# Folding expert weights by an accumulating DMA instead of matmuls, and attention products moved into the slot loop

### Which function is being tuned?

```python
def attn(x, Wq, Wk, Wv):                    # x: 16 x 256 x 128, 16 heads of 8
    q, k, v = per-head products of x with Wq, Wk, Wv
    scores = einsum('cthd,cthd->cth', q, k) / sqrt(128)
    probs = softmax(scores, axis=0)
    return (probs[..., None] * v.sum(axis=1)[:, None]).reshape(16, 256, 128)

def ffn(x, ...):
    scores = softmax(x @ gate_w + gate_b)   # 16 experts, top 2
    y = sum over the two experts e of cw[e] * ((silu(x@w1[e]+b1[e]) * (x@w3[e]+b3[e])) @ w2[e] + b2[e])
    z = (silu(x @ sw1 + sb1) * (x @ sw3 + sb3)) @ sw2 + sb2
    return y + z

xn = layernorm(x)
return x + attn(xn, ...) + ffn(xn, ...)
```

### Which lines change?

The fold leaves TensorE. A small load brings the first weight row (`wneg`), GpSimd negates it, SyncE stores it to DRAM and loads it from there into all 128 partitions of `w13`; then a DMA of GpSimd's queue, issued ahead of the 64 scatters, adds the weights onto it (`accum_op`). The host rotates the weights by one row. `high` and `split` read `w13` in SBUF instead of PSUM, and the first `high` waits for the accumulating DMA. `fold`, its constants, its semaphore and the pacing by it are gone.

Attention shares stay in SBUF (`pr`), and the product goes to SBUF (`ap`). Groups 0 to 3 are attended to where they were; chunks 8 to 15 in slots 2 to 17 of the loop, product and sum in turn. TensorE's slot 2 waits for the scores (`s_pr`) and no longer for the attention (`s_ax`).

Ahead of the dense pairs: logits of groups 2 and 3 stand before `early(1)` on TensorE, the copies of groups 2 and 3 before `early(0)` and `deviation(3)` before `early(1)` on ScalarE, and the last statistics before `invert(2)` on VectorE.

```diff
@@ SyncE
-            for g in range(3):
+            for g in range(2):
                 load_x(g)
+            sp.dma_start(wneg[:], d["w13"][WP:P, :].rearrange("a (p w) -> (a p) w", p=P)).then_inc(l_wn, 16)
+            load_x(2)
             sp.dma_start(kc[:], d["kc"]).then_inc(l_kc, 16)
...
             sp.dma_start(braw[:], d["biases"]).then_inc(l_b, 16)
+            sp.wait_ge(k_wn, 1)
+            sp.dma_start(wdram.rearrange("a (p w) -> (a p) w", p=P), wneg[:]).then_inc(d_wn, 16)
             sp.wait_ge(k_fz, 2)
...
-            sp.dma_start(w13, d["w13"]).then_inc(l_w13, 16)
+            sp.wait_ge(d_wn, 16)
+            sp.dma_start(w13, wdram.to_broadcast([P, NBIAS])).then_inc(d_wb, 16)
             sp.dma_start(w2, d["w2"]).then_inc(l_w2, 16)
...
-            sp.wait_ge(s_w, KEPT)
+            sp.wait_ge(s_wh, KEPT)
+            sp.wait_ge(s_wl, KEPT)
@@ GpSimd
             pool.memset(XR[:, :, P:P + 1], 1.0)
+            pool.wait_ge(l_wn, 16)
+            pool.tensor_scalar(wneg[:], wneg[:], -1.0, None, ALU.mult).then_inc(k_wn, 1)
             pool.wait_ge(l_kc, 16)
...
                 ins.then_inc(s_xp, 1)
+
+            pool.wait_ge(d_wb, 16)
+            pool.dma_start(w13, d["w13"], accum_op=ALU.add, max_dma_last_dim=NBIAS).then_inc(d_wa, 16)
             ch.sync()
...
-                            if n in PACE_W:
-                                pool.wait_ge(s_w, PACE_W[n])
@@ VectorE
-            invert(2)
-            stats(7)
+            stats(7)
+            invert(2)
...
+            def attend_product(g, k):
+                c = g * 2 + k
+                prv = pr[:, c, :]...to_broadcast([P, 2, H, D])
+                vbv = Vb[:, c:c + 1, :]...to_broadcast([P, 2, H, D])
+                return dve.tensor_tensor(ap[:, k, :]..., prv, vbv, ALU.mult)
...
+            def attend_late(n):
+                c = CFRONT + n // 2
+                if n % 2 == 0:
+                    if c >= CFRONT + 2:
+                        dve.wait_ge(s_ax, c - 1)
+                    attend_product(c // 2, c % 2).then_inc(s_at, 1)
+                else:
+                    dve.wait_ge(s_at, c + 1)
+                    dve.wait_ge(s_za, c // 2 + 1)
+                    v = X[:, c * CL:(c + 1) * CL, :].rearrange("p t e -> p (t e)")
+                    dve.tensor_tensor(v, ap[:, c % 2, :], v, ALU.add).then_inc(s_ax, 1)
...
             def split(q):
                 dve.wait_ge(s_wh, q + 1)
-                dve.tensor_tensor(w13l[0:WP, cols], PS[0:WP, 5, 0:WQ], w13h[0:WP, cols].bitcast(F32), ALU.subtract)
+                dve.tensor_tensor(w13l[0:WP, cols], w13[0:WP, cols], w13h[0:WP, cols].bitcast(F32), ALU.subtract)
...
-            attend(4, True)
...
-            attend(5, True)
...
-            attend(6, False)
...
             def dense_six():
-                attend(7, False)
                 add_z(6)
...
                 run(j)
+                if 2 <= j < 2 + 2 * (C - CFRONT):
+                    attend_late(j - 2)
@@ ScalarE
             def high(q):
-                act.wait_ge(s_w, q + 1)
-                act.activation(w13h[0:WP, q * WQ:(q + 1) * WQ], PS[0:WP, 5, 0:WQ], ACT.Copy)
+                if q == 0:
+                    act.wait_ge(d_wa, 16)
+                act.activation(w13h[0:WP, cols], w13[0:WP, cols], ACT.Copy)
...
             deviation(1)
-            early(0)
             copies(2)
             copies(3)
             deviation(2)
+            early(0)
+            deviation(3)
             early(1)
-            deviation(3)
@@ TensorE
-            def fold(q):
...
-                pe.matmul(PS[:, 5, 0:WQ], kc[:, K_FOLD:K_FOLD + P], w13[:, q * WQ:(q + 1) * WQ],
-                          start=True, stop=True).then_inc(s_w, 1)
...
-            early(1)
             logits(2)
             logits(3)
+            early(1)
...
-            fold(0)            # and fold(1) to fold(10) further down
...
                     if j == 2:
-                        pe.wait_ge(s_ax, NG)
+                        pe.wait_ge(s_pr, NG)
@@ host
-        "w13": w13.transpose(1, 0, 2).reshape(P, NE * F2),
+        "w13": np.roll(w13.transpose(1, 0, 2).reshape(P, NE * F2), -1, axis=0),
```

More of the change, by code:

```diff
@@ L64 @@
 LOOPED = 60
+CFRONT = 8
 NW = 11
@@ L73 @@
 PACE_Y = {12: 1, 17: 2, 22: 3, 28: 4, 29: 5, 34: 6, 35: 7, 37: 8}
-PACE_W = {21: 1, 24: 2, 26: 3, 31: 4, 40: 5, 44: 6, 50: 7, 53: 8, 57: 9, 60: 10}
 PACE_Z = {10: 1, 16: 2, 39: 4, 46: 5, 52: 6}
@@ L88 @@
 K_PAD = K_TOK2 + NT
-K_FOLD = K_PAD + NZ
-K_RND = K_FOLD + P
+K_RND = K_PAD + NZ
 K_STEP = K_RND + LV * NE
@@ L141, in build @@
         bdram = nc.dram_tensor("bdram", (2, NBIAS), F32).ap()
+        wdram = nc.dram_tensor("wdram", (1, NBIAS), F32).ap()
         kc = sb("kc", [P, KW])
@@ L170, in build @@
         braw = sb("braw", [P, NBIAS // P])
+        wneg = sb("wneg", [P, NBIAS // P])
         bhi = sb("bhi", [P, NBIAS // P], F32R)
@@ L180, in build @@
         pr = sb("pr", [P, C, 2 * H])
+        ap = sd[:].rearrange("p (k c) r -> p k (c r)", k=2)
         alt = sb("alt", [P, NT, 2])
@@ L228, in build @@
         l_x = [sem(f"l_x{g}") for g in range(NG)]
-        l_kc, l_ws, l_sw, l_s2, l_w13, l_w2, l_b = (sem(n) for n in ("l_kc", "l_ws", "l_sw", "l_s2", "l_w13", "l_w2", "l_b"))
+        l_kc, l_ws, l_sw, l_s2, l_w2, l_b = (sem(n) for n in ("l_kc", "l_ws", "l_sw", "l_s2", "l_w2", "l_b"))
         cd, ca, cp = sem("cd"), sem("ca"), sem("cp")
@@ L250, in build @@
         p_gate = sem("p_gate")
-        s_w, s_wh, s_wl = sem("s_w"), sem("s_wh"), sem("s_wl")
+        s_wh, s_wl = sem("s_wh"), sem("s_wl")
+        l_wn, k_wn, d_wn, d_wb, d_wa = (sem(n) for n in ("l_wn", "k_wn", "d_wn", "d_wb", "d_wa"))
         s_f1, s_f2 = sem("s_f1"), sem("s_f2")
@@ L635, in add_z @@
                 dve.tensor_tensor(v, PS[:, 5 if g < 2 else 4, :], v, ALU.add).then_inc(s_za, 1)
[L637 to L649, removed]
-                v = X[:, g * GT:(g + 1) * GT, :].rearrange("p t e -> p (t e)")
-                dve.tensor_tensor(v, PS[:, 7, :], v, ALU.add).then_inc(s_ax, 1)
-                dve.wait_ge(s_ax, g + 1)
+            def attend_product(g, k):
+                c = g * 2 + k
+                prv = pr[:, c, :].rearrange("p (b h) -> p b h", b=2).rearrange(
+                    "p b (h a) -> p b h a", a=1).to_broadcast([P, 2, H, D])
+                vbv = Vb[:, c:c + 1, :].rearrange("p a (h e) -> p a h e", h=H).to_broadcast([P, 2, H, D])
+                return dve.tensor_tensor(ap[:, k, :].rearrange("p (b h e) -> p b h e", b=2, h=H), prv, vbv, ALU.mult)
@@ new lines, in attend @@
+            def attend(g):
+                attend_product(g, 0)
+                attend_product(g, 1).then_inc(s_at, 2)
+                dve.wait_ge(s_at, 2 * g + 2)
+                dve.wait_ge(s_za, g + 1)
+                v = X[:, g * GT:(g + 1) * GT, :].rearrange("p t e -> p (t e)")
+                dve.tensor_tensor(v, ap[:].rearrange("p k w -> p (k w)"), v, ALU.add).then_inc(s_ax, 2)
+                dve.wait_ge(s_ax, 2 * g + 2)
+            def attend_late(n):
[9 more added lines that the diff above has]
+                    dve.tensor_tensor(v, ap[:, c % 2, :], v, ALU.add).then_inc(s_ax, 1)
@@ L671, in split @@
                 cols = slice(q * WQ, (q + 1) * WQ)
-                dve.tensor_tensor(w13l[0:WP, cols], PS[0:WP, 5, 0:WQ], w13h[0:WP, cols].bitcast(F32), ALU.subtract).then_inc(s_wl, 1)
+                dve.tensor_tensor(w13l[0:WP, cols], w13[0:WP, cols], w13h[0:WP, cols].bitcast(F32), ALU.subtract).then_inc(s_wl, 1)
             def shift_scores():
@@ L686, in shares @@
                 ch.sync(dve.reciprocal(mxa[:], mxa[:]))
-                ch.sync(dve.tensor_tensor(PS[:, 6, :].rearrange("p (c r) -> p c r", c=C), pr[:],
+                ch.sync(dve.tensor_tensor(pr[:], pr[:],
                                           mxa[:].rearrange("p (a r) -> p a r", a=1).to_broadcast([P, C, 2 * H]), ALU.mult))
@@ L742, in _ @@
             add_z(4)
-            attend(0, True)
+            attend(0)
             gated_up(5, 2)
-            attend(1, True)
+            attend(1)
             split(6)
             gated_up(6, 0)
-            attend(2, True)
-            attend(3, True)
+            attend(2)
+            attend(3)
             split(7)
             gated_up(6, 1)
-            attend(4, True)
             gated_up(6, 2)
@@ L756, in _ @@
             gated_up(7, 0)
-            attend(5, True)
             gated_up(7, 1)
             split(9)
-            dve.wait_ge(s_w, RAW)
+            dve.wait_ge(s_wh, RAW)
             dve.memset(Wk[64:96, UN * P:(UN + 4) * P], 1.0).then_inc(k_r1, 1)
             gated_up(7, 2)
-            attend(6, False)
             split(10)
@@ L859, in high @@
             def high(q):
-                act.wait_ge(s_w, q + 1)
-                act.activation(w13h[0:WP, q * WQ:(q + 1) * WQ], PS[0:WP, 5, 0:WQ], ACT.Copy).then_inc(s_wh, 1)
+                if q == 0:
+                    act.wait_ge(d_wa, 16)
+                cols = slice(q * WQ, (q + 1) * WQ)
```

(14 more changed lines are left out.)

### What did one profiled run look like?

One profiled execution on the slowest core, in us unless ns is written; L12 is line 12 of the kernel. 1 busy time (PEld: TensorE's weight loads), 2 busy tenths in 40 slices (PEclk: granted clock), 3 DMA queues, 4 the chain that ended last, 5 costly groups with the idle time before them and its releaser, 6 DMA issues.

```text
span 219.7 us, 4875 instructions
## 1 busy us (share of the span) xinstructions
PE 209.1 (95%) x1311; PEld 167.1 (76%) x1311; DVE 177.3 (81%) x507; ACT 118.0 (54%) x337; POOL 152.2 (69%) x171
## 2 busy tenths in 40 slices
PE   7899989999999999999799999999999999999990
PEld 6665569675468865645689999999999998899950
DVE  5999895889897998899567777777777778798884
ACT  2329798412402283244166666766766766676711
POOL 8216557777777777777737777777777777577772
PEclk9969996999999999999999999999999999999999
DMA  6999941121244755111103343434343467848878
GB/s 185 341 355 425 244 118 61 54 70 54 76 149 143 275 152 138 54 55 69 55 27 103 103 115 106 117 102 127 91 120 113 115 188 220 282 119 245 256 228 274
DMA packets 27580, 33.61 MB, mean 153 GB/s; under 512 B 4818, under 2 KB 23506, under 8 KB 27202
## 3 DMA queue, kind: packets, MB, share of 16 engines
q1 hardware_dynamic: 22436, 22.89, 35.6%
q0 software_dynamic: 4576, 9.91, 12.8%
q10 hardware_dynamic: 544, 0.52, 0.7%
HBM read 18.97 MB, written 14.33 MB: 152 GB/s over the span
## 4 chain that ended last, share of the span: by engine, by line
PE 49%; issue 21%; POOL 9%; DVE 8%; DMA 7%; ACT 3%; SPq 2%; POOLq 0%
PE PS L1049 10%; POOL ydram L456 9%; PE PS L1016 6%; PE PS L1017 6%; PE PS L1180 4%; PE PS L1201 4%; PE PS L1026 3%; PE PS L1004 3%; PE PS L985 3%; DMA kc<-in_kc 3%; PE PS L1035 2%; PE PS L1036 2%; DMA ydram<-fw 2%; DMA fw<-xslot 2%; PE PS L973 1%
## 5 line engine op out<-in xcount | busy, mean ns | idle before, releaser
L456 POOL DMA_INDIRECT ydram<-fw x79 | 76.3, 966 | 28.1 <-issue 24.0
L447 POOL DMA_INDIRECT xslot<-XR,idx x64 | 61.6, 962 | 23.9 <-issue 16.8
L1201 PE MATMUL PS<-fw 89*128 (+1 forms) x316 | 48.4, 275 | 0.1
L1201 PEld LDWEIGHTS PS<-fw 89*128 89x128 f32 (+1 forms) x316 | 41.4, 190 | 0.5 <-issue 0.3
L775 DVE TENSOR_TENSOR prod<-prod,PS 128x176 f32<-128x176 f32 x79 | 26.7, 338 | 16.3 <-ACT prod L943 15.7
L943 ACT ACTIVATE prod<-PS 128x176 f32<-128x176 f32 x79 | 25.1, 318 | 17.3 <-PE PS L1180 15.9
L939 ACT ACTIVATE rxh<-PS 128x128 fp32r<-128x128 f32 x79 | 22.0, 278 | 20.5 <-PE PS L1170 20.0
L1180 PE MATMUL PS<-w13h,rxh 128*128 x79 | 32.2, 408 | 0.2 <-DVE rxl L771 0.2
L947 ACT ACTIVATE fw<-PS 88x256 f32<-88x256 f32 x79 | 30.1, 380 | 0.6 <-PE PS L1190 0.6
L779 DVE TENSOR_SCALAR fw<-PS,fw 128x128 f32<-128x128 f32 x79 | 27.7, 351 | 1.2 <-PE PS L1201 0.8
L1049 PEld LDWEIGHTS PS<-sw,sS 128*128 128x128 f32 (+1 forms) x192 | 23.9, 203 | 4.1 <-issue 3.5
(11 more groups left out here) (148 smaller groups left out, 335.0 us busy)
## 6 DMA issues: line engine op xcount, KB each, us to landing
fw<-xslot SPq DMA_DIRECT2D x79, 72.0 KB
fw<-in_w SPq DMA_DIRECT2D x1, 2816.0 KB, 16.5
X<-in_x SPq DMA_DIRECT2D x8, 256.0 KB, 5.9
XR<-ydram SPq DMA_DIRECT2D x4, 512.0 KB, 4.8
fw<-in_w SPq DMA_DIRECT2D x1, 1536.0 KB, 18.9
xnT<-ydram SPq DMA_DIRECT2D x3, 512.0 KB, 4.2
out<-X SPq DMA_DIRECT2D x5, 256.0 KB, 3.3
ydram<-fw POOLq DMA_INDIRECT x79, 2.4
```

The source lines that it names most:

```text
L447: pool.indirect_dma_start(xslot, bass.IndirectOffsetOnAxis(ap=idx[:, k, t:t + 1], axis=0), XR[:, t, :], None).then_inc(d_sc[k][h][q], 16)
L456: pool.indirect_dma_start(ydram, bass.IndirectOffsetOnAxis(ap=RX[:, v, TOK:TOK + 1].bitcast(I32), axis=0), yb[:, v, :], None).then_inc(d_y ...
L1201: ins = pe.matmul(PS[:, 6 + b, 0:P], raT[0:n, b, k * P:(k + 1) * P], w2[0:n, bass.ds(e * 2 * P + k * P, P)], start=(k == 0), stop=(k == 1))
```

### How fast was the old version?

| | before |
|---|---|
| median of 3 runs | 222.07 us (221.54 to 224.18) |
| the profiled execution's own time | 221.5 us |
| its span | 219.7 us |
| busy in the span: PE, DVE, ACT, POOL | 209.1, 177.3, 118.0, 152.2 us |
| mean granted TensorE clock | 0.984 |

### What happened to the run time?

The edit cost 1.2% of the run time.

| | before | after |
|---|---|---|
| median of 10 timed runs | 222.44 us (220.63 to 224.75) | 224.25 us (223.35 to 226.36) |
| the profiled execution's own time | 221.5 us | 222.32 us |
| its span | 219.7 us | 220.4 us |
| busy: PE, DVE, ACT, POOL | 209.1, 177.3, 118.0, 152.2 us | 206.0, 175.6, 116.9, 157.7 us |
| mean granted TensorE clock | 0.984 | 0.971 |

The ratio is 1.0115, with a 95% interval from 1.0065 to 1.0165: slower by about 2.5 us, within 2%. The ratio is taken over fast executions alone, while the medians also hold some in which the chip ran a per cent or two slower. The profiled execution of the changed kernel is quicker than each of the ten timed ones, so the two profiles show only 0.8 us of the difference.

The account below looks back on a forecast made before the run. GpSimd's unbroken scatter train was taken as the bound, TensorE limiting the front part. Span 219.7 - 4.0 (wait and stalls) + 0.6 (later start) is near 216; with 2 us outside, about 218: predicted 217.8 us, range 214.5 to 221.5.

Parts of the forecast that it names:

- GpSimd, not TensorE, sets the pace, so that of TensorE's gain only the wait for the first result counts: Between token and result scatters: GpSimd's 2.86 us wait goes; with part of the small stalls, 3 to 4.5 us gained.
- TensorE reaches the loop some 10 us earlier: Front part: about 11.3 us of matmuls leave TensorE and half the attention moves into the loop, so it arrives earlier.
- GpSimd's train of 143 scatters stays as long as it is: GpSimd's 64 token and 79 result scatters keep their length, so little of TensorE's 10 us counts.
- The strongest danger, a slow accumulating DMA or a late broadcast: Ahead of the scatters: they land late, second set and first `high` wait 8 us or more, 227 us; over 2% slower 0.08.
- The start of the train, 0 to 1.5 us later: First token scatter: GpSimd waits for the broadcast, landing at 27 to 30 us, plus an issue of 1 to 1.5 us.
- The lead absorbs the late attention in the loop: Loop: late attention costs VectorE about 0.45 us in each of 16 slots, which the lead absorbs.
- TensorE's lead takes away part of the 1.6 us of small stalls in the loop: 79 result scatters: 12 buffers let TensorE run ahead, recovering part of the stalls (101.6 us taken against 99.9).

### Why the forecast of a gain turned out wrong

**Main cause.** The forecast was 217.8 us, a gain of 2%; the measured ratio is 1.0115, slower by 2.5 us. The gain was eaten on GpSimd, the engine that sets the pace. The 64 scatters of token rows took it 84.80 us in place of 81.57, since VectorE's weight splits and its attention products and sums now read both operands from SBUF, and such an instruction can hold up a scatter that it meets. Two kernels that both keep the old order of the front part show the price: with both operands in SBUF the ratio to the kernel before was 1.0069, with one operand of the splits and of the early attention back in PSUM it was 0.9941, 2.8 us less with intervals apart. (The second computes other numbers in the low part of the weights; that this matters to the time is not ruled out, but nothing points to it.)

In the profiles the last scatter should have ended 3.4 us earlier by the forecast and ended 0.82 us later. Of these 4.2 us the longer train is 3.23, the smaller gain from the wait and the small stalls 0.76 (3.24 and not 4.0), the start 0.23.

**GpSimd, not TensorE, sets the pace, so that of TensorE's gain only the wait for the first result counts: right.** The fold's 11.3 us of matmuls left TensorE, and what came of it was that the first result scatter no longer waits: 0.31 us in place of 2.85. That is 2.54 us and not the 2.86 counted, as about 0.3 us stands between any two scatters.

**TensorE reaches the loop some 10 us earlier: mis-sized, without harm to the sum.** Its first slot began 1.5 us earlier (100.8 and not 102.2 us) and the first result was ready 2.46 us earlier. From 30 to 110 us TensorE stood idle 4.5 us where it had been 2.4, 1.8 us of it in one wait for VectorE's table of slots, and its granted clock was 0.68 from 30 to 40 us and 0.83 from 60 to 70, against 0.83 and 1.00 before. Where the rest went was not worked out.

**"GpSimd's train of 143 scatters stays as long as it is": this is the step that failed.** The count stayed and the length did not. The mean token scatter went from 962 to 1012 ns, and the 64 took 3.23 us more, against a forecast gain of about 4 us less 0.6; the forecast put this term at nothing without asking what the moved operands would do to GpSimd. Two runs show the cause from either side: splits and early attention with a PSUM operand brought the train from 84.80 to 82.81 us; splits with two SBUF operands, put into the kernel before, lengthened its train from 81.57 to 83.60 us with no accumulating DMA in it, some 1.2 us of that beside the splits and 0.8 beside two unchanged instructions of the same kind. (That kernel was no slower, ratio 0.9984, as its wait for the first result took up the length.) In five scatters that started under such an instruction the end came 0.83 to 0.85 us after its end.

**The strongest danger, a slow accumulating DMA or a late broadcast, did not come.** The broadcast landed at 25.6 us and not at 27 to 30. The accumulating DMA's issue ended at 27.78 us and GpSimd then idled for 2.60 us, and the first `high`, which waits for its landing, started at 54.10 us and not at 52.01, 2.1 us later and not 8.

The Trainium skill, SBUF — State Buffer, section "Who interferes with whom", says that a VectorE instruction with two SBUF inputs contends with a GpSimd instruction that reads SBUF. The runs agree with that rule: the scatters take their indices from SBUF, and they were held up beside the splits that read two SBUF operands and not beside those that read one from PSUM. The same section reports a probe in which `tensor_tensor` did not stall a DMA of GpSimd; for these indirect scatters the measurement says otherwise, by 0.66 us for one (1.62 against 0.96).

**The start of the train, 0 to 1.5 us later: the size held (0.83 us), the reason did not.** It was laid to the wait for the broadcast. The reason that the runs show is the new order in front of the dense pairs, which the forecast passed over. With the old order alone put back, the broadcast and the accumulating DMA still ahead of the scatters, the first scatter started at 29.35 us and not 30.38, both at a granted clock of 1.00 until then. What this start is worth in time is less sure. The ratio fell from 1.0115 to 1.0069 (intervals 1.0065 to 1.0165, and 1.0030 to 1.0107, which overlap; the same step without the collisions went from 1.0019 to 0.9941, and these intervals overlap too), but in the profiles the train grew by 1.02 us at the same time and the last scatter ended no earlier (216.69 and 216.38 us). How much of it is TensorE's order and how much VectorE's reciprocal is open: with only the reciprocal put back, in the kernel with PSUM operands, the granted clock of the profile was 0.71 to 0.72 from 12 to 24 us and hid it, and the timed runs showed no gain (1.0053 with it, 1.0019 without).

**The lead absorbs the late attention in the loop: right.** The mean result scatter took 967 ns, against 966 before.

**TensorE's lead takes away part of the 1.6 us of small stalls in the loop: mis-sized.** The sum had some 1.1 us of it; the 79 result scatters took 100.89 us and not 101.59, a gain of 0.70. TensorE cannot run far ahead, as each slot's buffer is reloaded only after the result scatter twelve slots earlier. Chain of waits of the changed kernel, 185 to 221 us:

```profile
181.22 4.96 DMA ydram<-fw
186.33 0.33 SPq L341
...
188.45 4.33 DMA fw<-xslot
192.83 0.33 PE PS L1175
```

One scatter took 5 us to land (the median is 2.4) and the reload behind it 4.3 us (the median is 1.9). From 185 to 200 us the DMA engines are busy for 0.70 of the time, against 0.42 from 116 to 185, as the last chunks are fetched there. TensorE needs about 1.26 us for a slot, as GpSimd does, and so doesn't catch up. With the old order and a PSUM operand back, the result scatters still took 101.43 us and the token scatters 83.24 us; the last scatter ended at 214.81 us, 0.75 us earlier than in the kernel before, and the ratio was 0.9941 and not the 2% forecast.

**What stays open.** The rows account for a loss of 0.8 us, the timed runs say 2.5. The changed kernel's profiled execution was quicker than all ten timed ones. One thing that varies is the granted clock before the first scatter: in the three other profiles of kernels with the new order on TensorE and ScalarE it was low somewhere between 12 and 24 us and the first scatter came at 31.53, 32.75 and 33.22 us. Whether this is the difference was not tested. Open is also what lengthens a scatter that starts first: one met by a split 0.46 us into it kept its 0.96 us, one met 0.52 us into it took 1.33.

### What carries over to other kernels?

Find the engine that issues without a break and ask of every moved operand what it does to that engine: here an operand moved from PSUM to SBUF on VectorE cost nothing on VectorE and 2.8 us on GpSimd. Work taken off a busy engine is worth only the wait that others spend on it (2.5 us here, for 11.3 us of matmuls), and a reorder "ahead" of filler work can take away what covered a latency. Compare the mean time of the pacing engine's instructions before and after first: 962 against 1012 ns pointed to the cause at once.

### What did the runs show of the hardware?

- An indirect scatter of GpSimd takes 0.96 us, and longer beside a VectorE instruction with two SBUF operands in some phases only: 1.23, 1.24, 1.29 and 1.34 us where that instruction was in flight at the scatter's start and ended 0.39 to 0.51 us into it, 1.62 us where it began 0.10 us into it, 1.33 us where it began 0.52 us into it, and 0.96 us where it began 0.46 us into another.
- The accumulating DMA of 2.8 MB costs GpSimd 1.55 us of issue. The DMA engines stood at 0.84 to 1.04 busy (in stretches of 6 us) from 30 to 48 us with it, against 0.17 to 0.20 before, and the scatters issued meanwhile mostly kept their 0.96 to 0.97 us.
- TensorE's granted clock falls for a few us in the front part at places that change from run to run: it was 0.56 from 12 to 15 us in the profile of the kernel before, and 1.00 up to 30 us in that of the changed one. With the granted clock at 0.50 and 0.55 (0.50 is the lower level, 1.2 GHz) in two stretches of the kernel whose splits and early attention have a PSUM operand, its first scatter started at 32.75 us, 2.4 us later than in the changed kernel. TensorE had been busy for 2.87 of the 3 us ahead of them:

```profile
18.00:21.00 3.00, 3.00 (x5) 1.28 (x5) 2.86 (x17) 0.97 (x3) 1.28 (x2) 0.50 0.94 390
21.00:24.00 3.00, 3.00 (x5) 1.02 (x4) 2.79 (x7) 2.34 (x3) 3.00 (x5) 0.55 1.15 390
```

The columns are the stretch, its length, busy time of PE, PEld, DVE, ACT and POOL, granted clock, DMA share and GB/s.
